# A graph layer on one core: combined weights built in pieces between the first edge tiles, and transposed rows in two PSUM banks

**Profiler page.** One profiled execution on the slowest core, in us unless ns is written; L12 is line 12 of the kernel. 1 busy time (PEld: TensorE's weight loads), 2 busy tenths in 40 slices (PEclk: granted clock), 3 DMA queues, 4 the chain that ended last, 5 costly groups with the idle time before them and its releaser, 6 DMA issues.

```text
span 2331.7 us, 48260 instructions
## 1 busy us (share of the span) xinstructions
PE 2169.8 (93%) x10620; PEld 1660.7 (71%) x10620; DVE 1968.0 (84%) x6321; ACT 1534.3 (66%) x3158; POOL 1759.6 (75%) x1824
## 2 busy tenths in 40 slices
PE   6989899988988999969999999999999999999995
PEld 4777777767777777747777777777777777777774
DVE  6767676766776776749999999999999999999998
ACT  3444444444443444447888888888888888888887
POOL 5666666655666666458888888888888888888885
PEclk9999999999999999989999999999999999999998
DMA  5666666655666666566777777677777776777764
GB/s 163 228 221 227 219 220 226 221 201 207 226 221 208 222 216 215 212 235 196 249 236 248 245 243 248 239 242 240 241 235 243 244 242 234 244 246 239 245 234 139
DMA packets 206646, 528.21 MB, mean 227 GB/s; under 512 B 58696, under 2 KB 67680, under 8 KB 206608
## 3 DMA queue, kind: packets, MB, share of 16 engines
q1 hardware_dynamic: 124168, 320.62, 39.1%
q0 software_dynamic: 81600, 206.79, 27.3%
q10 hardware_dynamic: 840, 0.40, 0.1%
HBM read 475.46 MB, written 207.08 MB: 293 GB/s over the span
## 4 chain that ended last, share of the span: by engine, by line
DVE 30%; PE 26%; issue 20%; DMA 7%; another core or an unknown queue 6%; POOL 6%; ACT 3%; SPq 1%; DVEq 1%; POOLq 0%; ACTq 0%
PE banks L1097 23%; DMA xts<-in_xt 6%; DVE uu L1050 4%; DVE diff L1022 4%; DVE tg L1039 4%; DVE st L1075 4%; DVE zd L1027 3%; PE banks L1112 3%; DVE oh L1002 2%; POOL mg L394 2%; POOL xb L521 2%; DVE msg L785 1%; DVE npre L1016 1%; DVE nmr L1070 1%
## 5 line engine op out<-in xcount | busy, mean ns | idle before, releaser
L1097 PE MATMUL banks<-whh,xts 128*128 128x512 f32 (+1 forms) x1568 | 561.1, 485 | 0.0
L394 POOL DMA_INDIRECT mg<-messages,rows_now x392 | 449.5, 1147 | 95.7 <-issue 87.2
L593 ACT ACTIVATE msg<-banks 128x512 fp32r<-128x512 f32 (+1 forms) x392 | 186.4, 493 | 317.1 <-PE banks L1097 186.9
L1097 PEld LDWEIGHTS banks<-whh,xts 128*128 128x128 f32 x1568 | 269.2, 189 | 151.6 <-issue 141.1
L394 POOL DMA_INDIRECT xsrc<-in_x,src_now x196 | 192.5, 982 | 229.2 <-remote 104.6
L1097 PE MATMUL banks<-mg,oh 128*128 128x512 f32 (+1 forms) x1568 | 322.3, 348 | 25.6 <-DMA mg<-messages,rows_now 20.1
L1097 PE MATMUL banks<-wsh,silh 128*128 128x512 f32 (+1 forms) x784 | 275.9, 352 | 74.3 <-DVE msg L785 71.0
L664 ACT ACTIVATE banks<-banks,rcount 128x768 f32<-128x768 f32 x392 | 326.3, 871 | 26.1 <-PE banks L1097 15.3
L1097 PEld LDWEIGHTS banks<-mg,oh 128*128 128x128 f32 x1568 | 253.3, 189 | 122.0 <-issue 87.2
L785 DVE TENSOR_TENSOR msg<-banks,msg 128x512 fp32r<-128x512 f32 (+1 forms) x392 | 203.9, 552 | 153.7 <-ACT msg L593 104.7
L1097 PE MATMUL banks<-wsh,sill 128*128 128x512 f32 (+1 forms) x784 | 270.9, 346 | 0.0
(11 more groups left out here) (141 smaller groups left out, 5488.6 us busy)
## 6 DMA issues: line engine op xcount, KB each, us to landing
messages<-msg SPq DMA_DIRECT2D x196, 772.0 KB
xts<-in_xt SPq DMA_DIRECT2D x196, 256.0 KB
xs<-in_x SPq DMA_DIRECT2D x196, 256.0 KB
out_y<-yy SPq DMA_DIRECT2D x196, 256.0 KB
near<-tile_blocks SPq DMA_DIRECT2D x49, 128.0 KB
mg<-messages,rows_now POOLq DMA_INDIRECT x392
xsrc<-in_x,src_now POOLq DMA_INDIRECT x196
xdst<-in_x,dst_now POOLq DMA_INDIRECT x196
```

The lines of the kernel that those rows point to most:

```text
L394: nc.gpsimd.indirect_dma_start(out=dst_tile, out_offset=None, in_=rows, in_offset=bass.IndirectOffsetOnAxis(ap=table, axis=0), bounds_chec ...
L593: nc.scalar.activation(msg[:, u % EU, n0:n1], p_g[:, part, 0:n1 - n0], ACT.Copy).then_inc(e_gh[part], 1)
L1097: return nc.tensor.matmul(out_, lhsT, rhs, start=start, stop=stop, skip_group_check=skip)
```

**Timings so far.**

| what | value |
|---|---|
| time, median of 3 | 2206.5 us (2206.39 to 2207.7) |
| span of the profiled execution | 2331.7 us |
| PE / DVE / ACT / POOL busy | 2169.8 / 1968.0 / 1534.3 / 1759.6 us |
| count product of tiles 0, 1, 2, 3, 4 starts at | 11.19, 14.95, 17.95, 20.96, 34.35 us |
| PE busy from 200 to 900 us (edge stage) | 630.21 of 700 us |
| `w1h` begins (first transfer of W1 landed) | 7.66 us |
| granted clock, whole span | 0.979 |

**Computes.**

```python
# x: 50000 x 256, src/dst: 25000 edges, all float32
h = concat([x[row], x[col]], -1)                       # gathered rows, 25000 x 512
msgs = silu(h @ W1.T + b1) @ W2.T + b2
agg = segment_sum(msgs, row, 50000) / (cnt + 1e-8)
gi = agg @ w_ih.T + b_ih
gh = x @ w_hh.T + b_hh
r, z = sigmoid(i_r + h_r), sigmoid(i_z + h_z)
n = tanh(i_n + r * h_n)
x_new = (1 - z) * n + z * x
out = layernorm(x + gamma * norm(x_new) + beta)
```

**Patch.** The loads of W2 and W_ih move ahead of W1. Half of the combined weight (`combined(0)`) is made before slot 0 and half between slots 0 and 1; the bias product comes before slot 3; the split of W1 comes after slot 1 on ScalarE and after slot 2 on VectorE; and the node weights' split leaves the set-up and is done by halves in slots 8 to 11. Transposed rows go in turn into the first bank and into the bank `p_tab`, which the edge tiles did not use, and TensorE waits for the split of the tile before the last one.

```diff
-        pe_t, p_cum = pn[0][:, 0, 0, :], pn[0][:, 0, 1, :]
-        p_tab, p_cnt = pn[0][:, 1, 0, :], pn[0][:, 1, 1, :]
+        p_cum, p_tab, p_cnt = pn[0][:, 0, 1, :], pn[0][:, 1, 0, :], pn[0][:, 1, 1, :]
+        p_turned = (pn[0][:, 0, 0, :], p_tab)
...
@@ block.sync
+            sp.dma_start(w2s[:, :, :], w2.rearrange("(k p) n -> p k n", p=P)).then_inc(ld_w2, 16)
+            sp.dma_start(wih[:, :, :], wiht.rearrange("(k p) n -> p k n", p=P)).then_inc(ld_w2, 16)
             sp.dma_start(stage[:, :, :], w1t.rearrange("(k p) n -> p k n", p=P)).then_inc(ld_w1, 16)
...
@@ block.scalar
-            act.wait_ge(ld_w1, 16)
-            nc.scalar.activation(w1h[:, :, :], stage[:, :, :], ACT.Copy).then_inc(w1_hi, 1)
...
-            for n in range(QUAD):
-                edge_slot(0, n)
-            for i in range(KC):
+            def combined_hi(i):
                 act.wait_ge(wc_mm, i + 1)
                 for c, (n0, n1) in enumerate(((0, 2 * D), (2 * D, G3))):
                     nc.scalar.activation(wsh[:, i, n0:n1], (p_hid, p_g)[i][:, c, 0:n1 - n0], ACT.Copy).then_inc(wc_hi, 1)
-            act.wait_ge(ld_w2, 16 * W2_LOADS)
-            act.wait_ge(ld_w, 16 * W_LOADS)
-            nc.scalar.activation(wxh[:, :, :], whh[:, :, :], ACT.Copy).then_inc(wx_hi, 1)
-            act.wait_ge(wx_lo, 1)
+
+            combined_hi(0)
+            edge_slot(0, 0)
+            combined_hi(1)
+            edge_slot(0, 1)
+            act.wait_ge(ld_w1, 16)
+            nc.scalar.activation(w1h[:, :, :], stage[:, :, :], ACT.Copy).then_inc(w1_hi, 1)
+            edge_slot(0, 2)
             act.wait_ge(rb_mm, 1)
             nc.scalar.activation(bias_c[:, 0:2 * D], p_hid[:, 0, :], ACT.Copy).then_inc(rb_cp, 1)
             nc.scalar.activation(bias_c[:, 2 * D:G3], p_hid[:, 1, 0:D], ACT.Copy).then_inc(rb_cp, 1)
+            edge_slot(0, 3)
...
             def tail(n):
+                if n in (QUAD + 4, QUAD + 6):
+                    c = (n - QUAD - 4) // 2
+                    act.wait_ge(ld_w, 16 * W_LOADS)
+                    nc.scalar.activation(wxh[:, c, :], whh[:, c, :], ACT.Copy).then_inc(wx_hi, 1)
...
@@ block.vector
             edge_block(0, 0)
-            for n in range(QUAD):
-                edge_slot(0, n)
...
+            combined_lo(0)
+            edge_slot(0, 0)
+            combined_lo(1)
+            edge_slot(0, 1)
+            dve.wait_ge(ld_b, 16 * B_LOADS)
+            for k in range(KC):
+                nc.vector.tensor_scalar(b2b[:, k, :], ones[:, :].bitcast(f32), b2s[:, k:k + 1], None, ALU.mult)\
+                    .then_inc(b2_ready, 1)
+            edge_slot(0, 2)
+            dve.wait_ge(w1_hi, 1)
+            nc.vector.tensor_tensor(w1l[:, :, :], stage[:, :, :], w1h[:, :, :].bitcast(f32), ALU.subtract)\
+                .then_inc(w1_ready, 1)
+            edge_slot(0, 3)
...
             def bias_step(n):
+                if n in (QUAD + 5, QUAD + 7):
+                    c = (n - QUAD - 5) // 2
+                    dve.wait_ge(wx_hi, c + 1)
+                    nc.vector.tensor_tensor(wxl[:, c, :], whh[:, c, :], wxh[:, c, :].bitcast(f32), ALU.subtract)\
+                        .then_inc(wx_lo, 1)
...
@@ block.tensor
-                need(pe, e_lo, t)
+                need(pe, e_lo, t - 1)
                 for c in range(2 * KC):
                     tile = (xsrc if c < KC else xdst)[:, u % XE, (c % KC) * P:(c % KC + 1) * P]
-                    last = nc.tensor.transpose(pe_t[:, c * P:(c + 1) * P], tile, ident)
+                    last = nc.tensor.transpose(p_turned[u % 2][:, c * P:(c + 1) * P], tile, ident)
                 last.then_inc(e_xt, 1)
...
+            pe.wait_ge(ld_w2, 16 * W2_LOADS)
+            combined(0)
+            edge_slot(0, 0)
+            pe.wait_ge(bt_cp, 2)
+            combined(1)
+            edge_slot(0, 1)
+            edge_slot(0, 2)
             pe.wait_ge(b2_ready, KC)
             pe.wait_ge(wc_lo, 2)
             # bias product, as before
+            edge_slot(0, 3)
             pe.wait_ge(w1_ready, 1)
```

More of the change, by code:

```diff
@@ L173, in gnn_layer @@
         pn = [ctx.enter_context(nc.psum_tensor(f"banks{i}", [P, 2, 2, 512], f32)) for i in range(2)]
-        pe_t, p_cum = pn[0][:, 0, 0, :], pn[0][:, 0, 1, :]
-        p_tab, p_cnt = pn[0][:, 1, 0, :], pn[0][:, 1, 1, :]
+        p_cum, p_tab, p_cnt = pn[0][:, 0, 1, :], pn[0][:, 1, 0, :], pn[0][:, 1, 1, :]
+        p_turned = (pn[0][:, 0, 0, :], p_tab)
         p_hid, p_g = pn[1][:, 0, :, :], pn[1][:, 1, :, :]
         ld_e, ld_c, ld_w1, ld_w2, ld_w = sem("ld_e"), sem("ld_c"), sem("ld_w1"), sem("ld_w2"), sem("ld_w")
+        ld_b = sem("ld_b")
         idx_ready, w1_hi, w1_ready = sem("idx_ready"), sem("w1_hi"), sem("w1_ready")
@@ L273, in gnn_layer @@
         block = ctx.enter_context(nc.Block())
-        W2_LOADS = 6
+        W2_LOADS = 2
+        B_LOADS = 4
         W_LOADS = 6
@@ L293, in _ @@
             more += [(b1s[:, k:k + 1], b1[k * P:(k + 1) * P].rearrange("(p a) -> p a", a=1)) for k in range(KC)]
-            more += [(w2s[:, :, :], w2.rearrange("(k p) n -> p k n", p=P)),
-                     (wih[:, :, :], wiht.rearrange("(k p) n -> p k n", p=P))]
             for a, b in more:
-                sp.dma_start(a, b).then_inc(ld_w2, 16)
-            assert len(more) == W2_LOADS
+                sp.dma_start(a, b).then_inc(ld_b, 16)
+            assert len(more) == B_LOADS
             more = [(whh[:, :, :], whht.rearrange("(k p) n -> p k n", p=P)),
@@ L574, in edge_hi @@
                 nc.scalar.activation(eh[:, u // QUAD, :, (u % QUAD) * P:(u % QUAD + 1) * P],
-                                     pe_t.rearrange("p (c e) -> p c e", c=2 * KC), ACT.Copy).then_inc(e_hi, 1)
+                                     p_turned[u % 2].rearrange("p (c e) -> p c e", c=2 * KC), ACT.Copy).then_inc(e_hi, 1)
             def edge_silu(g, u):
@@ L617, in _ @@
             nc.scalar.activation(bias_c[:, 2 * D:G3], p_hid[:, 1, 0:D], ACT.Copy).then_inc(rb_cp, 1)
+            edge_slot(0, 3)
+            act.wait_ge(ld_b, 16 * B_LOADS)
             def tail(n):
+                if n in (QUAD + 4, QUAD + 6):
+                    c = (n - QUAD - 4) // 2
+                    act.wait_ge(ld_w, 16 * W_LOADS)
+                    nc.scalar.activation(wxh[:, c, :], whh[:, c, :], ACT.Copy).then_inc(wx_hi, 1)
                 if n == TILES + 4:
@@ L717, in _ @@
                                            in1=locf[:, :], op0=ALU.mult, op1=ALU.add).then_inc(st_empty, 1)
-            dve.wait_ge(w1_hi, 1)
-            nc.vector.tensor_tensor(w1l[:, :, :], stage[:, :, :], w1h[:, :, :].bitcast(f32), ALU.subtract)\
-                .then_inc(w1_ready, 1)
             def edge_lo(g, u):
@@ L726, in edge_lo @@
                 need(dve, e_hid[1], k - 1)
-                nc.vector.tensor_tensor(el[at], pe_t.rearrange("p (c e) -> p c e", c=2 * KC), eh[at].bitcast(f32),
+                nc.vector.tensor_tensor(el[at], p_turned[u % 2].rearrange("p (c e) -> p c e", c=2 * KC), eh[at].bitcast(f32),
                                         ALU.subtract).then_inc(e_lo, 1)
@@ L814, in edge_slot, with combined_lo @@
                     edge_message_lo(g, u, 1)
-            edge_block(0, 0)
-            for n in range(QUAD):
-                edge_slot(0, n)
[L819 to L823, removed]
+            def combined_lo(i):
                 for c, (n0, n1) in enumerate(((0, 2 * D), (2 * D, G3))):
@@ L827, in _ @@
                                             wsh[:, i, n0:n1].bitcast(f32), ALU.subtract).then_inc(wc_lo, 1)
-            dve.wait_ge(wx_hi, 1)
-            nc.vector.tensor_tensor(wxl[:, :, :], whh[:, :, :], wxh[:, :, :].bitcast(f32), ALU.subtract).then_inc(wx_lo, 1)
+            edge_block(0, 0)
+            combined_lo(0)
[11 more added lines that the diff above has]
+            edge_slot(0, 3)
             code = p_tab[:, 0:BLOCKS].bitcast(i32)
@@ L860, in bias_step @@
             def bias_step(n):
+                if n in (QUAD + 5, QUAD + 7):
[3 more added lines that the diff above has]
+                        .then_inc(wx_lo, 1)
                 if n == QUAD:
+                    dve.wait_ge(ld_w, 16 * W_LOADS)
                     nc.vector.memset(bias_rows[:, :].bitcast(f32), 0.0).then_inc(rb_step, 1)
@@ L1166, in edge_slot, with combined @@
                     edge_project(*ago(g, u, LAG))
[L1168 to L1174, removed]
+            def combined(i):
                 for c, (n0, n1) in enumerate(((0, 2 * D), (2 * D, G3))):
```

**Outcome.** About level: a run takes 0.32% less time than it did.

| what | before | after |
|---|---|---|
| time, median of 10 runs each | 2206.44 us (2204.29 to 2208.78) | 2200.32 us (2196.66 to 2202.63) |
| ratio of the times | | 0.9968, 95% interval 0.9960 to 0.9976 |
| count product of tiles 0 to 4 starts at | 11.19, 14.95, 17.95, 20.96, 34.35 us | 14.45, 17.84, 21.02, 24.38, 26.80 us |
| the same of tile 9 | 51.81 us | 44.47 us |

The change makes the kernel faster by 0.32%, 7.1 us by the ratio (5.3 to 8.8 us by its interval); the two medians as they stand differ by 6.1 us. The profiled execution of the kernel after spans 2199.4 us at a mean granted clock of 0.990, near its time of 2200 us.

The account below looks back on a forecast made before the run. TensorE was taken to bound the edge stage after its first 60 us, with VectorE limiting slots 4 to 11. Slot 4 earlier by 4.5 us, less 1.0 given back, is 3.5 us: 2203.0 us, range 2197.5 to 2208.5.

Parts of the forecast that it names:

- the outcome given the highest chance, within 0.2%: Whole kernel: time within 0.2% of before, chance 0.50; faster by over 0.2% had 0.38, slower by over 0.2% 0.12.
- Slot 4 earlier by 4.5 us: Edge-stage start: following three streams with old durations, slot 4 comes at 29.5 to 30 us, 4.5 us earlier.
- The 2.5 us wait for the bias copies goes: Set-up between slots 3 and 4: TensorE's 2.5 us wait, held back by the 1.76 us node weights' split, goes.
- The products partly hidden among the slots: Set-up: 9.7 us of products move into slot waits; the first half, some 3.5 us, delays slot 0 by about 2.5.
- 1 us given back by the split in slots 9 and 11: Slots 4 to 11, VectorE busy 9.22 us of 10: node split halves, 1.76 us together, cost 1 us.
- The second bank brings nothing: Loop: count product before a transpose already waits for `ohb`, made after split `el`; `el` waits are 2.6 us in 800.
- The way to slower: Loop turns: 25 waits, 63.3 us, a tenth longer cost 6.3 us, giving 2209.3 us; slower by over 0.2% had chance 0.12.

**Why the prediction was right, and which of its terms were mis-sized.**

The main cause of the outcome is that slot 4 of the edge stage starts earlier, 26.80 us against 34.35 in the trace of the kernel before, and that TensorE, which is full from slot 9 on, carries this to the end of the stage. From the count product of tile 9 to that of the last tile it takes 793.6 us, in the changed kernel as in six others with the same loop. A kernel with only the bank change took as long as the kernel before (ratio 1.0006), and its profile is undisturbed; against it, tile 9 and the last tile both come 8.3 us earlier. The time fell by 7.1 us (ratio 0.9968).

The prediction was that slot 4 comes earlier, that part is given back by the full VectorE, that the second bank brings nothing, and that the time is 2203.0 us in a range from 2197.5 to 2208.5. Direction and place of the gain were right, and the time is in the range; the gain was about twice the 3.5 us forecast, and the outcome given the highest chance, within 0.2%, did not come. Point by point:

- **Slot 4 earlier by 4.5 us: too small, it was 7.55 us.** This is the mis-sized term. The streams were followed with the durations of the kernel before, and those of its first slots are TensorE's at its lower level (1.2 GHz): 0.51 us for a 128x392 product, and transposes of 0.63 us a pair. With the first half of the combined weight ahead of slot 0, TensorE works without a break from 9.4 to 17.6 us and is at the higher level (2.4 GHz) from slot 0 on, 0.33 and 0.38 us for the same. What the level is worth was measured in the old order: with it held by filler products between the slots, slots 1 to 3 came 2.42 us apart instead of 3.0, the combined weight took 5.33 us instead of 7.00, slot 4 came at 31.75 us instead of 34.35, and the kernel took 2204.0 us (ratio 0.9986), 3.1 us less. In the new order the gain lies in the slots alone: the combined weight's two halves took 4.76 and 2.75 us, together no less than before, and the first of them had been put at 3.5 us. That the level fills most of the 3 us between 4.5 and 7.55 is an inference, as no run holds the new order at the lower level. The page "TensorE: Matmul & The Clock Gate" of the Trainium skill, section "What's actually happening", says that the array's clock is throttled by default and that activity releases it. The run with fillers agrees: the count product of tile 0 took 0.34 us in it and 0.51 without them.
- **The 2.5 us wait for the bias copies goes: right as a place, too large as the split's share.** With the node weights' split alone moved to slots 8 to 11, the wait was 1.07 us instead of 2.50, and the kernel took 2203.05 us (ratio 0.9988). The rest of the wait is the bias copies themselves; it vanished only with slot 3 placed behind the bias product.
- **The products partly hidden among the slots: right, and the largest part by the starts.** With the level held and the split moved, but the products still in one block, slot 4 counted at 30.85 us; the full change has 26.80. The 4.0 us between them are the laying of the products between the slots, with the 1.07 us of the bias copies among them. Its first half delays slot 0's count by 3.3 us, but its transposes, which had to wait for the gathered rows anyway, only by 2.4 (12.19 to 14.62 us). This part was found as a remainder and not run by itself.
- **1 us given back by the split in slots 9 and 11: it was not.** The count products of tiles 10 to 13 stay 4.27 us apart (48.72, 52.99, 57.26, 61.52 us). VectorE is busy 9.95 us of 10 from 44 to 54 us, but what TensorE's next count product needs, `ohb`, stands in VectorE's stream ahead of the split, and the one behind the split still came in time: the `ohb` of tile 11 ended at 52.91 us, and TensorE took it at 52.99. So the margin was small, 0.08 us. The lead at slot 4, 7.55 us, is 7.34 us at slot 9. A busy share of 9.22 in 10 was read as the limit of slots 4 to 11; TensorE waits for VectorE up to the count product of tile 9, and not behind it.
- **The second bank brings nothing: right.** The bank change alone gave a ratio of 1.0006 (0.9996 to 1.0016). The count product ahead of each transpose waits for a VectorE instruction that stands behind the split of the transposed rows.
- **The way to slower, a loop that stalls 63.3 us at its turns: it had no ground.** Those waits came from a profiled execution of 2331.7 us for a kernel that takes 2206. A kernel with the same loop but for the bank, profiled at 2206.5 us, has none of them, nor have the traces of six others. The 125 us between span and time were known ahead, and should have ruled out any price taken from waits that such an execution shows. The price also gave 2209.3 us, which lies outside the stated range. The loop has 22 turns, not 23, and the waits were 25.

The Trainium skill, page "TensorE: Matmul & The Clock Gate", section "Seeing it yourself", warns that the recorded events of the clock gate are not always reliable. Here the granted clock is 1.00 in the stretches in which the kernel before took 0.51 us for a 128x392 product and the kernel after 0.33; with 72 early products on TensorE, the same 0.51 us stands beside a granted clock of 0.50.

What stays open is how the gain divides. By times the level brings 3.1 us, the moved split 2.6, both together 4.9, and the laying of the products 2.2 more, which makes the 7.1; each has an uncertainty of about 2 us. By the starts of slot 4 they are 2.6, 0.9 on top of it, and 4.0. That the level and the order work on each other is likely, as each change of the order changes TensorE's pauses, and was not separated further. With the node weights' split put back into the changed kernel the ratio was 0.9975 (0.9965 to 0.9986), so its share there is not shown by the times.

**What to carry to other kernels.**

In a set-up that all engines walk through in order, lay its products into the waits of the first iterations, and keep what only a later stage needs out of it: put it in a stage that another engine bounds, behind what that engine needs next. Before pricing such a move, look whether the same product has the same duration on both sides of it; here the moved work also brought TensorE to its higher level earlier, worth 2.6 us at slot 4 in the old order. And compare a profile's span with the timed runs first; waits that only an execution much longer than the time shows are no property of the kernel.

**What the runs showed of the hardware.**

- The level of TensorE did not follow from the length of one pause. After 72 float16 products in the first 7 us, it was high at 9.88 us, after a pause of 3.19 us, and low at 11.61, after a further one of 1.32 us. In the kernel after, and with fillers, it stayed high through pauses of 1.58 and 2.30 us. The pause of 2.50 us ahead of slot 4 was followed by low level in the run with the 72 products (0.63 us for a 128x512 record from 34.99 us on, 0.39 again from 38.64), and not in the kernel before (about 0.39 us throughout).
- The granted clock does not always show the level: 1.00 beside 0.51 us for a 128x392 product in the kernel before, 0.50 beside the same 0.51 us in the run with the 72 products.
- One execution of the reordered kernel with the node split put back shows a granted clock of 0.66 from 24 to 28 us and 4.24 us for a product of 2.75, and yet the kernel's time was 0.9975 of before; single traces of the set-up differ by about 1 us from run to run: tile 9 by 0.94 us between the kernel before and the one with the bank change alone, the first product by 1.2 us between the two reordered kernels.
